# Two sorted expert stages of a decoder: from two halves of 8 groups to segments of 5, 7 and 4 groups

## The chip, the cores and the metric

The kernel runs on one core of a Trainium2 chip. TensorE multiplies matrices, VectorE and ScalarE work on tiles in SBUF and PSUM, GpSimd does small arithmetic and issues the indirect DMAs (scatter and gather of rows), SyncE issues the other DMAs. Each engine runs its own instructions in order, and engines wait for each other by semaphores. The metric is the time of one execution in microseconds (us), the median of three runs.

## The reference

A decoder of four layers works on x, 8192 rows (tokens) of 128 numbers. Every layer adds a self attention, a cross attention and a feed-forward part, each on the layer-normed x. The change touches the feed-forward parts of layers 0 and 3 alone, where a router sends each token to 2 of 8 experts:

```
def _L0_ffn_ref(tgt, Wr, br, W1, b1, W2, b2, gamma, beta):
    logits = jnp.einsum('bsd,ed->bse', tgt, Wr) + br
    top_v, top_i = jax.lax.top_k(logits, 2)
    top_w = jax.nn.softmax(top_v, axis=-1)
    ...
    h = jax.nn.relu(jnp.einsum('bsd,efd->bsef', tgt, W1) + b1)
    o = jnp.einsum('bsef,edf->bsed', h, W2) + b2
    tgt2 = jnp.einsum('bsed,bse->bsd', o, router_w)
    return _layer_norm(tgt + tgt2, gamma, beta)

def _L3_ffn_ref(x, gate_w, w_up, w_down, sg_gate, sg_up, sg_down):
    ...
    for e in range(E):
        y = jax.nn.silu(xf @ wg[e].T) * (xf @ wu[e].T) @ w_down[e].T
        out = out + comb[:, e:e + 1] * y
    shared = jax.nn.silu(xf @ sg_gate.T) * (xf @ sg_up.T) @ sg_down.T
    return (shared + out).reshape(b, t, d)
```

Layer 0 (stage L0f): experts 128 to 512 to 128 with relu, then a layer norm of row plus mixture. Layer 3 (stage L3f): gated experts 128 to 192 to 128, and a shared expert of the same shape that every token passes.

## The kernel before

The kernel runs the twelve parts one after the other, and x stays in SBUF. `sorted_experts_phase` is called for L0f and for L3f (`gated`). It computes only the two chosen experts of each token, by sorting: each row is written twice into a DRAM buffer (`sorted_rows`), at a slot in the room of its expert; then tiles of 256 rows of one expert are loaded, sent through the expert and stored in place; then each token gathers its two results and adds them with its weights. Slots that no token fills keep zeros, which an earlier stage (`alibi_phase`) writes over the whole buffer.

**Units.** A *group* is 4 x 128 tokens; there are 16. They form two *halves* of 8, with a room and a table each. For every expert a half holds a number of rows rounded up to whole tiles, so 8 groups (8192 slots, 32 tiles) may need up to 8 tiles more: 40 tiles a half, 80 in all. The table says for each tile which expert (row 0) and which 256-row block (row 1) it is. PER = 5 buffers hold loaded weights (`wc`), loaded rows (`rt`) and results (`yo`).

**Routing a group.** VectorE makes mean and variance (`norm.stats`), GpSimd the power -0.5 (`norm.pool`), VectorE the normalised rows (L712, `norm.rows`) in one of *two* buffers; TensorE turns them (L724), ScalarE copies them out (L738) and, in L0f, copies the rows to `xn_all` for the sum at the end (L1186). TensorE makes the logits (L1275); VectorE picks the two largest (`choose`), TensorE counts ranks within each expert (L1283 to L1287), VectorE makes the slots (`places`: L1449 `slots`, L1452 `there`, a second copy, in two buffers), and the weights (`weights`). GpSimd then issues eight scatters (L1132, `spread`). The rows of group m+2 wait (`next_rows`) until the scatters of group m have read their buffer.

**Order of the stage.** The *head* routes groups 0 to 7 with nothing beside it and tabulates (`tabulate(0)`); TensorE also routes group 8. Then 40 tiles of the first half run, with one group of the second half routed for every five tiles; then 40 tiles of the second half, with one group of the first half finished for every five tiles. The *tail* finishes groups 8 to 15. In L3f the shared expert runs on groups 0 to 7 within the head's routing and on 8 to 15 in the tail, from turned rows that ScalarE keeps in `later`.

**A tile.** SyncE looks up the expert (L1090) and block (L1091) and issues the load of weights (L1092) and rows (L1093). TensorE turns the rows (L1306), multiplies up (L1336; L1313 and on in L3f), ScalarE makes relu or silu (L1215), VectorE the product (L1489, L3f only), TensorE multiplies down (L1349; L1322 in L3f), VectorE takes the result out of PSUM (`yo`: L1500 in L0f, L1498 in L3f). SyncE waits for that result, looks up its block once more and stores it (L1096, L1097), then loads the tile five places on.

```
                        for i in range(PER):
                            sp.wait_ge(s["y"], here(h_, g, i) + 1)
                            store(here(h_, g, i), i)
                            if inside(h_, g, PER + i):
                                if h_ == 0 and final8(g) and i == 0:
                                    half_sent(1)
                                load(here(h_, g, PER + i), i)
```

**Finishing a group.** GpSimd copies its slots (L1138, `back`) and issues eight gathers (L1143) once all tiles of the half are stored; VectorE adds the gathered rows with their weights (L1527, `sums`, 8 instructions). In L0f mean and variance follow, GpSimd makes the power (L1148, L1150), VectorE scales and adds to x (L1556 to L1563).

**What sets the order.** Every engine's program is written out by hand in these units, with the five-tile loop as its frame (`half_groups`, `each_group`); there is no planner. GpSimd's program is: all spreads of groups 0 to 15, then all gathers.

Of the kernel before, what the change touches and what calls it, by code (L numbers as in the profile page):

```python
# [21 lines left out]
P = 128  # L22
D = 128
# [6 lines left out]
HG = GROUPS // 2  # L30
ROOM = N // 2
ST = 2 * P
PER = 5
HALF_ROWS = 8 * ROOM + HG * PER * ST
# [4 lines left out]
NEG = -3.0e38  # L39

# [16 lines left out]
class Core:  # L57


    def __init__(self, nc, ctx, dram):  # L60
        self.nc, self.ctx, self.dram = nc, ctx, dram
        self.x = self.sb(ctx, "x_resident", [P, TILES, D])
        self.ident = self.sb(ctx, "ident", [P, P])
        self.banks = ctx.enter_context(nc.psum_tensor("banks", [P, 8, 512], F32))

        self.waited = self.sem("waited")
        self.cleared = self.sem("cleared")
        self.zero = self.sb(ctx, "zero", [P, 1024])
        self.sorted = nc.dram_tensor("sorted_rows", [2 * HALF_ROWS, D], F32).ap()
        self.norm_sems = None  # L70
        self.norm_runs = 0
# [34 lines left out]


def final8(g):
    return isinstance(g, int) and g == HG - 1

# [643 lines left out]
def alibi_phase(core):  # L754
# [8 lines left out]
    with ExitStack() as ctx:  # L763
# [15 lines left out]
        with nc.Block("L0a") as block:  # L779
            @block.sync  # L780
            def _(sp):
# [7 lines left out]
                whole = core.sorted.rearrange("(p r) d -> p (r d)", p=P).rearrange("p (a n) -> p a n", n=1024)  # L789
                for n in range(4):  # L790
                    part = whole[:, 21 * n:21 * n + 21, :]
                    sp.dma_start(part, core.zero[:, :].unsqueeze(1).to_broadcast([P, 21, 1024])).then_inc(core.cleared, 16)
# [173 lines left out]
def half_groups(eng, body):  # L966

    body(0, 0)
    body(1, 1)
    with eng.Fori(0, HG // 2 - 2) as j:  # L970
        body(2 * j + 2, 0)
        body(2 * j + 3, 1)
    body(HG - 2, 0)
    body(HG - 1, 1)


def each_group(eng, half, body):

    if half:
        half_groups(eng, body)  # L980
    else:
        for g in range(HG):
            body(g, g % 2)


# [14 lines left out]
def sorted_experts_phase(core, name, gated):  # L1000
# [14 lines left out]
    ALL = 2 * HG * PER  # L1015
    s = sems(core, name, "loaded logits lg ex rank ranked slots total kept x step pool_step scat0 scat1 "
                         "xt xtc up gs h dn y comb var rstd2 table back restored sup sgs sh sdn sy "
                         + " ".join(f"ld{n} st{n}" for n in range(PER)) + " got0 got1")
    CHOOSE, SLOTS, WEIGHTS, TABLE = 8, 4, 3, 10
    ROUTE = CHOOSE + SLOTS + WEIGHTS  # L1020
    END = 1 if gated else 5
    rows_d = core.sorted
    with ExitStack() as ctx:
        sb = lambda n, shape, dt=F32: core.sb(ctx, f"{name}_{n}", shape, dt)
        norm = Norm(core, ctx, name, bufs=2)
# [3 lines left out]
        eoff, steps, tiles = sb("eoff", [P, 2, E]), sb("steps", [P, E, 16]), sb("tiles", [P, HG * PER])  # L1029
# [6 lines left out]
        slots, there, back = sb("slots", [P, 2 * TILES], U32), sb("there", [P, 2, 2 * TPG], U32), sb("back", [P, 2, 2 * TPG], U32)  # L1036
# [3 lines left out]
        m7, m7b = sb("m7", [P, HG * PER, E - 1]), sb("m7b", [P, HG * PER, E - 1])  # L1040
        ek, bk = sb("ek", [P, HG * PER]), sb("bk", [P, HG * PER])
        table = sb("table", [P, 2, ALL], I32)
# [6 lines left out]
        if gated:  # L1049
            gs = sb("gs", [P, 2, WIDE])  # L1050
            ws = sb("ws", [P, WROW])
            later = sb("later", [P, HG, GT])
        else:
            xn = sb("xn_all", [P, TILES, D])
# [4 lines left out]
        side = bank[:, 7, :]  # L1059
        ps_lg, ps_rank, ps_tot = side[:, 0:TPG * E], side[:, 32:32 + TPG * E], side[:, 64:64 + E]  # L1060
        ps_xt, ps_y = bank[:, 1, 0:ST], (bank[:, 2, 0:ST], bank[:, 3, 0:ST])
        ps_up = ((bank[:, 4, :], bank[:, 5, :]), (bank[:, 6, :], bank[:, 0, :]))
        loads = [(wr[:, :], dram["L3f_wr" if gated else "L0_wr"]),
# [12 lines left out]
        def here(h_, g, i):  # L1076

            return HG * PER * h_ + PER * g + i

        def inside(h_, g, i):  # L1080
            return not (h_ == 1 and isinstance(g, int) and g == HG - 1 and i >= PER)

        with nc.Block(name) as block:  # L1083
            @block.sync
            def _(sp):
# [3 lines left out]
                def load(k, n):  # L1089
                    e = sp.value_load(table[0:1, 0, bass.ds(k, 1)], min_val=0, max_val=E - 1)  # L1090
                    b = sp.value_load(table[0:1, 1, bass.ds(k, 1)], min_val=0, max_val=2 * HALF_ROWS // ST - 1)  # L1091
                    sp.dma_start(wc[:, n, :], cat[bass.ds(e, 1), :, :].rearrange("a p n -> p (a n)")).then_inc(s[f"ld{n}"], 16)  # L1092
                    sp.dma_start(rt[:, n, :, :], rows_d[bass.ds(b * ST, ST), :].rearrange("(a p) d -> p a d", p=P)).then_inc(s[f"ld{n}"], 16)  # L1093

                def store(k, n):
                    b = sp.value_load(table[0:1, 1, bass.ds(k, 1)], min_val=0, max_val=2 * HALF_ROWS // ST - 1)  # L1096
                    sp.dma_start(rows_d[bass.ds(b * ST, ST), :].rearrange("(a p) d -> p a d", p=P), yo[:, n, :, :]).then_inc(s[f"st{n}"], 16)  # L1097

                def half_sent(h_):
                    sp.wait_ge(s["table"], h_ + 1)  # L1100
                    for par in range(2):
                        sp.wait_ge(s[f"scat{par}"], 64 * HG * (h_ + 1))

                half_sent(0)
                for i in range(PER):
                    load(i, i)
                for h_ in range(2):
                    def group(g, par):
                        for i in range(PER):
                            sp.wait_ge(s["y"], here(h_, g, i) + 1)  # L1110
                            store(here(h_, g, i), i)
                            if inside(h_, g, PER + i):
                                if h_ == 0 and final8(g) and i == 0:
                                    half_sent(1)
                                load(here(h_, g, PER + i), i)

                    each_group(sp, h_, group)

            @block.gpsimd
            def _(pool):  # L1120
                norm.pool_setup(pool)

                def spread(m, par):
# [3 lines left out]
                    for t in range(TPG):  # L1127
                        if t == 2 and not (isinstance(m, int) and m + 2 >= GROUPS):
                            norm.pool(pool, m + 2)
                            pool.sem_inc(core.waited, 1)  # L1130
# [4 lines left out]
                def gather(m, par):  # L1135

                    pool.wait_ge(s["comb"], from0(m - 1))  # L1137
                    nc.gpsimd.tensor_copy(back[:, par, :], slots[:, bass.ds(2 * TPG * m, 2 * TPG)]).then_inc(s["back"], 1)  # L1138
                    pool.wait_ge(s["back"], m + 1)  # L1139
                    pool.sem_inc(core.waited, 1)  # L1140
                    for t in range(TPG):
                        for c in range(2):
                            nc.gpsimd.indirect_dma_start(yg[:, par, t, c, :], None, rows_d,  # L1143
# [18 lines left out]
                for h_ in range(2):  # L1162
                    stored(h_)
                    if h_ == 0:
                        gather(0, 0)
# [1948 lines left out]
```

## Time and profile before

| what | value |
|---|---|
| median of three runs | 4865.45 us (4858.15 to 4870.6) |
| profiled execution, its own time | 4880.38 us |
| its span | 4878.6 us |
| mean granted TensorE clock | 0.828 |
| TensorE matmul busy | 3566.5 us, 73% |
| VectorE busy | 3015.9 us, 62% |
| ScalarE busy | 1888.4 us, 39% |
| GpSimd busy | 1995.7 us, 41% |
| L0f: rows 0 to 15 routed, tiles, finished | about 475 to 1075 us of the span |
| L3f, to the end of the kernel | about 4287 to 4863 us |

The busy shares are averages over twelve stages. The two stages of the change take some 1176 us of the span, so they are read by windows of the trace: the head (routing alone), the two stretches of tiles, and the tail (finishing alone), each bounded by the first and last instruction of a kind.

### The profile page before, as it was taken

The numbers are of one execution on the slowest core, as the hardware profiler recorded it, in microseconds if no ns is written. First come the engines' busy times: TensorE is split into PE (matmuls) and PEld (weight loads), VectorE is DVE, ScalarE is ACT, GpSimd is POOL, SyncE is SP. The second block draws the span as 40 slices with busy tenths as digits, with TensorE's granted clock in tenths as the row PEclk, the third lists the DMA queues.
The fourth block names the chain that finished last, engine by engine and source line by source line (L and its number), as shares of the span: only waits on it lengthen the run. The fifth ranks groups of instructions, "written<-read, shape, count | busy, mean of one in ns | idle before, by whom it ended". The sixth has DMA issues, their size and how long they took to land. (4 is left out here: it accounts for less than half of the span.)

```text
span 4878.6 us, 118922 instructions
## 1 busy us (share of the span) xinstructions
PE 3566.5 (73%) x43656; PEld 2585.0 (53%) x43656; DVE 3015.9 (62%) x7797; ACT 1888.4 (39%) x3915; POOL 1995.7 (41%) x2077
## 2 busy tenths in 40 slices
PE   5797399809979797999895894205467769978985
PEld 4465288706646575666664663203245546655653
DVE  5797443449979742666664897982145549945433
ACT  2475044407857532333332772002111127723321
POOL 1486534468868521000000782107611123345435
PEclk9898599959989887999997996555578879957997
DMA  9200067610010000000001002203410000004662
GB/s 363 69 15 11 34 212 231 195 33 2 0 37 15 10 0 25 2 2 2 2 2 26 19 13 90 66 23 46 88 30 0 0 12 16 11 28 128 187 196 74
DMA packets 230451, 282.24 MB, mean 58 GB/s; under 512 B 44608, under 2 KB 172032, under 8 KB 229952
## 3 DMA queue, kind: packets, MB, share of 16 engines
q1 hardware_dynamic: 201088, 227.60, 15.5%
q0 software_dynamic: 28832, 44.15, 3.9%
q10 hardware_dynamic: 224, 6.29, 0.4%
q8 instruction: 205, 3.36, 0.3%
q14 instruction: 102, 0.84, 0.1%
HBM read 172.73 MB, written 105.22 MB: 57 GB/s over the span
## 5 line engine op out<-in xcount | busy, mean ns | idle before, releaser
L2194 POOL TENSOR_TENSOR L2a_rt<-L2a_mv,L2a_lift 128x4 f32<-128x4 f32 x16 | 3.2, 198 | 557.5 <-DVE L2a_mv L2451 557.5
L2464 DVE TENSOR_TENSOR L2a_act<-banks,L2a_sig 128x512 f32<-128x512 f32 x128 | 88.5, 691 | 227.6 <-ACT L2a_sig L2258 227.4
L1132 POOL DMA_INDIRECT sorted_rows<-L3f_xn,L3f_there x128 | 124.9, 976 | 156.6 <-DVE L3f_there L1452 110.6
L1132 POOL DMA_INDIRECT sorted_rows<-L0f_xn,L0f_there x128 | 124.9, 976 | 154.9 <-DVE L0f_there L1452 112.6
L2358 PEld LDWEIGHTS banks<-L2a_square,L2a_aT 128*128 128x128 f32 x1024 | 133.2, 196 | 82.8 <-ACT L2a_aT L2262 72.2
L1500 DVE TENSOR_TENSOR L0f_yo<-banks,L0f_wc 128x256 f32<-128x256 f32 x80 | 33.9, 424 | 205.8 <-PE banks L1349 205.6
L1349 PEld LDWEIGHTS banks<-L0f_wc,L0f_h 128*128 128x128 f32 x1280 | 155.4, 192 | 4.1
L1336 PE MATMUL banks<-L0f_xT,L0f_wc 128*128 128x256 f32 x640 | 156.0, 388 | 0.0
L1349 PE MATMUL banks<-L0f_wc,L0f_h 128*128 128x128 f32 x1280 | 155.6, 275 | 0.0
L2344 PE MATMUL banks<-L2a_fold,L2a_xrT 128*128 128x512 f32 x256 | 141.8, 637 | 14.7 <-issue 13.2
L1215 ACT ACTIVATE L0f_h<-banks,L0f_wc 128x256 f32<-128x256 f32 x320 | 132.0, 470 | 48.1 <-PE banks L1336 47.6
L2355 PE MATMUL banks<-L2a_fold,L2a_xrT 128*128 128x512 f32 x256 | 142.5, 639 | 7.8 <-DVE L2a_dh L2474 7.7
L1143 POOL DMA_INDIRECT L0f_yg<-sorted_rows,L0f_back x128 | 125.7, 982 | 49.1 <-issue 35.9
L2358 PE MATMUL banks<-L2a_square,L2a_aT 128*128 128x128 f32 x1024 | 145.3, 286 | 0.0
L1143 POOL DMA_INDIRECT L3f_yg<-sorted_rows,L3f_back x128 | 122.0, 953 | 49.0 <-issue 36.0
L269 POOL TENSOR_TENSOR L1a_sc<-L1a_sc,L1a_mx 128x1024 f32<-128x1024 f32 x64 | 121.8, 1903 | 49.3 <-DVE L1a_mx L571 48.6
L269 POOL TENSOR_TENSOR L2x_sc<-L2x_sc,L2x_mx 128x1024 f32<-128x1024 f32 x64 | 121.8, 1903 | 46.5 <-DVE L2x_mx L571 45.5
L269 POOL TENSOR_TENSOR L0x_sc<-L0x_sc,L0x_mx 128x1024 f32<-128x1024 f32 x64 | 121.9, 1904 | 45.5 <-DVE L0x_mx L571 45.0
L269 POOL TENSOR_TENSOR L1x_sc<-L1x_sc,L1x_mx 128x1024 f32<-128x1024 f32 x64 | 121.8, 1903 | 41.6 <-DVE L1x_mx L571 40.9
L1489 DVE TENSOR_TENSOR L3f_h<-banks,L3f_gs 128x384 f32<-128x384 f32 x80 | 44.4, 555 | 143.9 <-PE banks L1315 129.6
L1336 PEld LDWEIGHTS banks<-L0f_xT,L0f_wc 128*128 128x128 f32 x640 | 118.6, 196 | 13.6
L2819 POOL DMA_INDIRECT L2f_row<-L2f_rows,L2f_idx x64 | 63.2, 987 | 142.6 <-DVE L2f_idx L2921 123.4
(726 smaller groups left out, 11479.5 us busy)
## 6 DMA issues: line engine op xcount, KB each, us to landing
L0f_wc<-in_L_cat SPq DMA_DIRECT2D x80, 578.0 KB
sorted_rows<-zero SPq DMA_DIRECT2D x4, 10752.0 KB, 61.0
L3f_wc<-in_L3f_cat SPq DMA_DIRECT2D x80, 384.0 KB
L0f_rt<-sorted_rows SPq DMA_DIRECT2D x80, 128.0 KB
sorted_rows<-L0f_yo SPq DMA_DIRECT2D x80, 128.0 KB
L3f_rt<-sorted_rows SPq DMA_DIRECT2D x80, 128.0 KB
sorted_rows<-L3f_yo SPq DMA_DIRECT2D x80, 128.0 KB
L0x_kv<-in_ctxT SPq DMA_DIRECT2D x16, 256.0 KB
```

What stands on the lines that cost most here:

```text
L269: nc.gpsimd.tensor_tensor(out3, out3, bc(mx[:, t % TPG, :], 2, SEQ), ALU.subtract).then_inc(s["soft"], 1)
L1132: nc.gpsimd.indirect_dma_start(rows_d, bass.IndirectOffsetOnAxis(there[:, par, 2 * t + c:2 * t + c + 1], 0), norm.xns[par][:, t, :], None) ...
L1143: nc.gpsimd.indirect_dma_start(yg[:, par, t, c, :], None, rows_d, bass.IndirectOffsetOnAxis(back[:, par, 2 * t + c:2 * t + c + 1], 0)).the ...
L1215: last = nc.scalar.activation(h[:, q, ST * f:ST * f + ST], ps_up[q][b][:, ST * (f % 2):ST * (f % 2) + ST], ACT.Relu, bias=wc[:, i % PER, F ...
L1336: last = nc.tensor.matmul(ps_up[q][b][:, ST * (f % 2):ST * (f % 2) + ST], wc[:, n, P * f:P * f + P], xT[:, q, :], start=True, stop=True)
L1349: last = nc.tensor.matmul(ps_y[q][:, P * a:P * a + P], h[:, q, ST * f + P * a:ST * f + P * a + P], wc[:, n, UPW + P * f:UPW + P * f + P], ...
L1489: V.tensor_tensor(h[:, q, :], ps_up[q][1][:, 0:WIDE], gs[:, q, :], ALU.mult).then_inc(s["h"], 1)
L2344: mm(b_hid, xrT[:, t, :], fold[:, 0, HH * half:HH * half + HH, :].rearrange("p h d -> p (h d)"), start=True, stop=True).then_inc(s["hid"], 1)
L2355: mm(b_da, xrT[:, t, :], fold[:, 1, HH * half:HH * half + HH, :].rearrange("p h d -> p (h d)"), start=True, stop=False)
L2358: last = mm(b_da[:, D * j:D * j + D], aT[:, t, HH * half + j, :], square[:, :], start=False, stop=(j == HH - 1))
L2464: V.tensor_tensor(a, b_hid, sig[:, half, :], ALU.mult).then_inc(s["act"], 1)
L2819: nc.gpsimd.indirect_dma_start(row[:, e % DEPTH, :], None, rows_d, bass.IndirectOffsetOnAxis(idx[:, e:e + 1], 0)).then_inc(s[f"got{e % DEP ...
```

## The change

The two halves become three *segments* of 5, 7 and 4 groups, each with its own room in the buffer, its own table part and its own scatter semaphore. A segment of g groups has 4g + 8 tiles: 28, 36 and 24, 88 together, and the buffer grows from 86016 to 88064 rows. Six groups (the first segment and one more) are routed ahead of the tiles; every later one beside tiles that stand in a table by number; `finish_at` places the finishing of the first twelve groups likewise, and four are left for the end:

```
SEGS = (5, 7, 4)
    HEAD = SEGS[0] + 1
    route_at = {3 * n: HEAD + n for n in range(START[2] - HEAD)}
    route_at |= {TILE0[1] + 4 * n: START[2] + n for n in range(GROUPS - START[2])}
    finish_at = {TILE0[1] + 16 + 4 * n: n for n in range(START[1])}
    finish_at |= {TILE0[2] + 2 + 3 * n: START[1] + n for n in range(START[2] - START[1])}
    stream = []
    if gated:
        stream += [-1 - q for q in range(8)]
        between = {3 * n + 1: 4 + n for n in range(4)}
    for k in range(ALL):
        stream.append(k)
        if gated and k in between:
            stream += [-1 - 2 * between[k], -2 - 2 * between[k]]
    if gated:
        stream += [-1 - q for q in range(16, 32)]
```

So groups 6 to 11 start at tiles 0, 3, ... 15, groups 12 to 15 at tiles 28, 32, 36, 40; groups 0 to 4 are finished from tiles 44, 48, ... 60 and groups 5 to 11 from tiles 66, 69, ... 84. A part of the work stands at that tile, one at the next, one at the tile after. In L3f the shared expert's work is cut in items of 256 tokens that pass through the same pipeline as the tiles (`stream`; negative numbers): those of groups 0 to 3 in the head, of groups 4 to 7 between the first tiles, of groups 8 to 15 after the last tile, with the sums of one of the last four groups behind every four items. The turned rows of all groups stay in SBUF in L3f, so `later` and its copies go.

All normalised rows have one buffer, `xn_all`, with a place for each group, and the scatters and gathers read their addresses in `slots`, where they are written once. The two row buffers, the wait of new rows for older scatters, the copies `there` and `back`, and in L0f ScalarE's copy of the rows go:

```
-                            nc.gpsimd.indirect_dma_start(rows_d, bass.IndirectOffsetOnAxis(there[:, par, 2 * t + c:2 * t + c + 1], 0),
-                                                         norm.xns[par][:, t, :], None).then_inc(s[f"scat{par}"], 16)
...
+                            at = 2 * TPG * m + 2 * t + c
+                            nc.gpsimd.indirect_dma_start(rows_d, bass.IndirectOffsetOnAxis(slots[:, at:at + 1], 0), xn[:, TPG * m + t, :],
+                                                         None).then_inc(s[f"scat{SEG[m]}"], 16)
...
+                for m in range(GROUPS):
+                    if m + 2 < GROUPS:
+                        power(m + 2)
+                    spread(m)
+                for m in range(GROUPS):
+                    end(m - 1)
+                    if m in START:
+                        done = TILE0[START.index(m) + 1]
+                        for n in range(PER):
+                            pool.wait_ge(s[f"st{n}"], 16 * len(range(n, done, PER)))
+                        gather(m)
+                    if m + 1 < GROUPS and m + 1 not in START:
+                        gather(m + 1)
+                end(GROUPS - 1)
```

The table holds one word a tile, expert + 8 x block, and SyncE reads the word of a store ahead of its wait:

```
-                    e = sp.value_load(table[0:1, 0, bass.ds(k, 1)], min_val=0, max_val=E - 1)
-                    b = sp.value_load(table[0:1, 1, bass.ds(k, 1)], min_val=0, max_val=2 * HALF_ROWS // ST - 1)
...
+                    v = value(k)
+                    sp.dma_start(wc[:, n, :], cat[bass.ds(v % E, 1), :, :].rearrange("a p n -> p (a n)")).then_inc(s[f"ld{n}"], 16)
+                    sp.dma_start(rt[:, n, :, :], rows_d[bass.ds((v // E) * ST, ST), :].rearrange("(a p) d -> p a d", p=P)).then_inc(s[f"ld{n}"], 16)
...
+                for k in range(ALL):
+                    v = value(k)
+                    sp.wait_ge(s["y"], where[k] + 1)
+                    sp.dma_start(rows_d[bass.ds((v // E) * ST, ST), :].rearrange("(a p) d -> p a d", p=P), yo[:, k % PER, :, :]).then_inc(s[f"st{k % PER}"], 16)
+                    if k + PER < ALL:
+                        if k + PER in TILE0:
+                            sent(TILE0.index(k + PER))
+                        load(k + PER)
```

The loops over groups are written out instead of run by registers. VectorE's program for one item of the stream, after the change:

```
+                    if at[0] is not None:
+                        stats(at[0] + 2)
+                    if at[1] is not None:
+                        normal(at[1] + 1)
+                    if at[2] is not None:
+                        places(at[2])
+                    if i + 1 < len(stream):
+                        gate(i + 1)
+                    result(i)
...
+                    if at[0] is not None:
+                        choose(at[0])
+                    if at[2] is not None:
+                        weights(at[2])
...
+                    if done[0] is not None:
+                        normed(done[0] - 1)
+                    if done[1] is not None:
+                        sums(done[1])
+                    if done[2] is not None:
+                        variance(done[2])
...
+                    if k < 0 and k <= -20 and (-1 - k) % 4 == 3:
+                        sums(LAST + (-1 - k - 16) // 4)
```

The rows that follow are the instructions of one engine in the order of its program; xN is a run of N alike. First SyncE, one tile in the middle of L0f, before (L1096 looks up for the store, L1090 and L1091 for the load; ISA are register operations):

```order
L1096 TENSOR_LOAD L0f_table
L1096 ISA x2
L1097 ISA
L1097 DMA sorted_rows<-L0f_yo 128x2x128
L1090 TENSOR_LOAD L0f_table
L1090 ISA x2
L1091 TENSOR_LOAD L0f_table
L1091 ISA x2
L1092 ISA
L1092 DMA L0f_wc<-in_L_cat 128x1156
L1093 ISA
L1093 DMA L0f_rt<-sorted_rows 128x2x128
```

and the same piece after:

```order
L1106 TENSOR_LOAD L0f_table
L1106 ISA x2
L1126 ISA
L1126 DMA sorted_rows<-L0f_yo 128x2x128
L1106 TENSOR_LOAD L0f_table
L1106 ISA x2
L1112 ISA
L1112 DMA L0f_wc<-in_L_cat 128x1156
L1113 ISA
L1113 DMA L0f_rt<-sorted_rows 128x2x128
```

The wait for the result stands on L1096's look-up before, and behind the look-up (L1126) after; of three look-ups a tile two are left.

Next GpSimd in L0f, where the spreads end and the gathers begin; before:

```order
L1132 DMA sorted_rows<-L0f_xn,L0f_there 86016x128 x16
L1138 COPY L0f_back<-L0f_slots 128x8
L1143 DMA L0f_yg<-sorted_rows,L0f_back 128x128 x8
L1138 COPY L0f_back<-L0f_slots 128x8
L1143 DMA L0f_yg<-sorted_rows,L0f_back 128x128 x8
L1148 TENSOR_TENSOR L0f_rstd<-L0f_mv,L0f_rstd 128x4
L1150 TENSOR_TENSOR L0f_rstd<-L0f_rstd 128x4
```

and after:

```order
L1142 TENSOR_TENSOR L0f_rstd<-L0f_rstd,L0f_lift 128x4
L1151 DMA sorted_rows<-L0f_xn_all,L0f_slots 88064x128 x24
L1162 DMA L0f_yg<-sorted_rows,L0f_slots 128x128 x16
L1169 TENSOR_TENSOR L0f_rstd<-L0f_mv,L0f_lift 128x4
L1171 TENSOR_TENSOR L0f_rstd<-L0f_rstd,L0f_lift 128x4
L1162 DMA L0f_yg<-sorted_rows,L0f_slots 128x128 x8
```

The first gathers still stand behind the spread of group 15; the copies into `back` are gone. Group 15 has its place beside tile 42 now, where the finishing of group 0 starts at tile 44.

Last VectorE in L3f, from the end of one group's choice to its places; before (L1489 is the product of a tile's gate, L1498 its result, L712 the next group's rows):

```order
L1434 TENSOR_TENSOR L3f_dl<-L3f_l 128x4
L1489 TENSOR_TENSOR L3f_h<-banks,L3f_gs 128x384
L1498 COPY L3f_yo<-banks 128x256
L712 TENSOR_SCALAR L3f_xn<-x_resident,L3f_mv,L3f_rstd 128x128 x4
L1489 TENSOR_TENSOR L3f_h<-banks,L3f_gs 128x384
L1498 COPY L3f_yo<-banks 128x256
L1441 TENSOR_TENSOR L3f_rank<-banks,L3f_eoff 128x32
```

and after (L1480 is the product, L1492 a shared item's addition to x):

```order
L1432 TENSOR_TENSOR L3f_dl<-L3f_l 128x4
L1413 TENSOR_SCALAR L3f_xn_all<-x_resident,L3f_mv,L3f_rstd 128x128 x4
L1480 TENSOR_TENSOR L3f_h<-banks,L3f_gs 128x384
L1498 COPY L3f_yo<-banks 128x256
L1480 TENSOR_TENSOR L3f_h<-banks,L3f_gs 128x384
L1492 TENSOR_TENSOR x_resident<-x_resident,banks 128x256
L1480 TENSOR_TENSOR L3f_h<-banks,L3f_gs 128x384
L1492 TENSOR_TENSOR x_resident<-x_resident,banks 128x256
L1438 TENSOR_TENSOR L3f_rank<-banks,L3f_eoff 128x32
```

The next group's rows move ahead of the product and the result of a tile, and two items of the shared expert pass between choice and places.

## Rows read from the trace of the kernel before

**Rows 1.** Busy time of the engines by stretch; granted clock, DMA share and GB/s last.

```profile
core 0: us, PE busy (x) PEld busy (x) DVE busy (x) ACT busy (x) POOL busy (x), PEclk, DMA share, GB/s
633.00:788.00 155.00, 153.79 (x1103) 145.39 (x1101) 62.77 (x273) 81.69 (x204) 60.51 (x66) 1.00 0.73 220
800.00:960.00 160.00, 151.34 (x1027) 139.34 (x1025) 64.40 (x219) 78.78 (x194) 73.17 (x86) 1.00 0.77 227
4289.00:4431.00 142.00, 110.18 (x497) 79.24 (x497) 77.18 (x338) 34.70 (x48) 72.12 (x80) 0.61 0.08 28
4455.00:4600.00 145.00, 137.73 (x954) 96.39 (x954) 82.14 (x309) 57.51 (x106) 60.48 (x66) 0.96 0.63 188
4616.00:4765.00 149.00, 126.25 (x833) 82.44 (x831) 54.85 (x141) 32.04 (x74) 61.61 (x71) 0.98 0.65 190
4765.00:4862.00 97.00, 63.73 (x320) 41.62 (x320) 32.89 (x96) 12.17 (x23) 62.84 (x72) 0.72 0.17 45
```

**Rows 2.** Result tiles: count, duration ns min/median/max, first and last start us.

```profile
L1500 DVE TENSOR_TENSOR L0f_yo<-banks,L0f_wc x38: 417/425/426, 632.6 to 788.2; 128x256 f32<-128x256 f32 x38
L1500 DVE TENSOR_TENSOR L0f_yo<-banks,L0f_wc x41: 415/425/425, 799.8 to 959.4; 128x256 f32<-128x256 f32 x41
L1498 DVE COPY L3f_yo<-banks x36: 415/424/425, 4454.3 to 4593.2; 128x256 f32<-128x256 f32 x36
L1498 DVE COPY L3f_yo<-banks x41: 418/425/426, 4611.2 to 4764.4; 128x256 f32<-128x256 f32 x41
```

**Rows 3.** Slots and scatters of the heads; who waited (us, times).

```profile
L1132 POOL DMA_INDIRECT sorted_rows<-L0f_xn,L0f_there x57: 952/959/1187, 489.0 to 599.8; - x57
L1452 DVE CAST L0f_there<-L0f_slotf x8: 164/165/166, 487.9 to 598.8; 128x8 uint32<-128x8 f32 x8
  DVE L0f_xn L712: 41.9, 7
L1452 DVE CAST L3f_there<-L3f_slotf x8: 162/164/166, 4303.8 to 4422.4; 128x8 uint32<-128x8 f32 x8
```

**Rows 4.** Timeline of L0f's head: start, us, engine, line, idle before.

```profile
499.56 0.96 POOL L1132 DMA_INDIRECT sorted_rows<-L0f_xn,L0f_there  x1 [0.30 <-issue]
501.87 1.11 DVE L712 TENSOR_SCALAR L0f_xn<-x_resident,L0f_mv,L0f_rstd 128x128 f32<-128x128 f32 x4 [6.32 <-DMA sorted_rows<-L0f_xn,L0f_there]
```

**Rows 5.** Table look-ups of SyncE, both stages.

```profile
L1090 SPq TENSOR_LOAD <-L0f_table x80: 264/273/476, 612.3 to 943.5; - x80
L1090 SPq TENSOR_LOAD <-L3f_table x80: 262/273/398, 4436.0 to 4749.9; - x80
L1091 SPq TENSOR_LOAD <-L3f_table x80: 260/325/743, 4436.6 to 4750.5; - x80
L1096 SPq TENSOR_LOAD <-L3f_table x80: 262/269/424, 4454.8 to 4764.9; - x80
```

**Rows 6.** Timeline of SyncE, one cycle in L3f's second half.

```profile
4649.66 0.40 SPq L1097 DMA_DIRECT2D sorted_rows<-L3f_yo  x1
4651.58 0.35 SPq L1092 DMA_DIRECT2D L3f_wc<-in_L3f_cat  x1
4653.28 0.40 SPq L1097 DMA_DIRECT2D sorted_rows<-L3f_yo  x1
```

**Rows 7.** Gather and sum instructions of the tails.

```profile
L1138 POOL COPY L0f_back<-L0f_slots x8: 179/180/194, 963.9 to 1050.3; 128x8 uint32<-128x8 uint32 x4, 128x8 uint32 x4
L1138 POOL COPY L3f_back<-L3f_slots x8: 189/198/208, 4768.8 to 4846.3; 128x8 uint32<-128x8 uint32 x4, 128x8 uint32 x4
L1527 DVE SCALAR_TENSOR_TENSOR x_resident<-L3f_yg,L3f_wt,x_resident x64: 337/347/353, 4781.2 to 4860.8; 128x128 f32<-128x128 f32 x32, 128x128 f32 x32
```

**Rows 8.** Waits of TensorE for row loads: us, times, longest; L3f, then L0f.

```profile
PE banks L1306 <- DMA L3f_rt<-sorted_rows: 20.5, 24, 2.3
PE banks L1306 <- DMA L0f_rt<-sorted_rows: 6.8, 12, 1.6
```

More of the change, by code:

```diff
@@ L39, with seg_tiles, seg_rows @@
 NEG = -3.0e38
+def seg_tiles(groups):
+    return 2 * groups * GT // ST + 8
+def seg_rows(groups):
+    return 8 * groups * GT + seg_tiles(groups) * ST
+SORTED_ROWS = sum(seg_rows(g) for g in SEGS)
 class Chain:
@@ L1074, in sorted_experts_phase, with ends, offset @@
         cat = dram["L3f_cat" if gated else "L0_cat"]
[L1076 to L1081, printed above, removed]
+        def ends(m):
+            return m + 1 in START
+        def offset(at, k, off):
+            return at.get(k - off)
         with nc.Block(name) as block:
@@ L1105, in _, with value @@
[L1105 to L1117, printed above, removed]
+                def value(k):
+                    return sp.value_load(table[0:1, k:k + 1], min_val=0, max_val=SORTED_ROWS // ST * E - 1)
@@ new lines, in _ @@
+                turn_group(0)
+                for m in range(HEAD):
+                    logits(m)
+                    turn_group(m + 1)
+                    if gated and m < 4:
+                        up(2 * m)
+                        up(2 * m + 1)
+                    ranks(m)
+                    if ends(m):
+                        totals(m)
+                    if gated and m < 4:
+                        down(2 * m)
+                        down(2 * m + 1)
+                pe.wait_ge(s["slots"], HEAD)
@@ L1450, in places @@
[L1450 to L1456 removed]
+                    V.tensor_copy(slots[:, 2 * TPG * m:2 * TPG * m + 2 * TPG], slotf[:, :, :].rearrange("p t c -> p (t c)")).then_inc(s["slots"], 1)
@@ new lines, in _ @@
+                position = [0]
+                stats(0)
+                stats(1)
+                normal(0)
+                for m in range(HEAD):
+                    normal(m + 1)
+                    stats(m + 2)
+                    choose(m)
+                    if gated and m < 4:
+                        gate(2 * m)
+                        gate(2 * m + 1)
+                    places(m)
+                    weights(m)
+                    if ends(m):
+                        tabulate(m)
+                    if gated and m < 4:
+                        result(2 * m)
+                        result(2 * m + 1)
@@ L1646, in sorted_experts_phase @@
+                if not gated:
+                    for m in range(LAST, GROUPS):
+                        normed(m - 1)
+                        sums(m)
+                        variance(m)
+                    normed(GROUPS - 1)
     retire(core, s)
```

750 lines of the change are left out of this document (312 added, 438 removed).

## The prediction

> **What bounds the kernel now.** I began with the stage table [rows 1], cut at the two sorted expert stages, L0f and L3f. Between 633 and 788 us, TensorE is busy 153.79 of 155 us at clock 1.00: L0f's tiles are bound by TensorE. L3f's second half of tiles is not: 126.25 of 149 us. In L3f's head (4289 to 4431) TensorE is busy 110.18 of 142 us at clock 0.61, a chain and no full engine.
>
> The results of the tiles give the pace [rows 2]: 37 intervals in 155.6 us and 40 in 159.6 us for L0f, 35 in 138.9 us and 40 in 153.2 us for L3f. The heads come next [rows 3]: slots appear every 15.84 us in L0f (487.9 to 598.8, 7 steps) and every 16.94 us in L3f. In L0f the normalised rows waited 41.9 us, 7 times, for scatters that still read the two buffers. The timeline shows why [rows 3, 4]: GpSimd issues a group's eight scatters and its power step from 489.0 to 500.52 (499.56 + 0.96), 11.5 us, and VectorE starts the next rows only at 501.87.
>
> SyncE's own rows come last [rows 5, 6]. In L3f's second half one store follows the other after 3.62 us (4649.66 to 4653.28), while a tile costs TensorE 126.25/38.9 = 3.25 us (149 of 153.2 us hold 38.9 of 40 tiles). Three look-ups in the table, 0.27 to 0.33 us each, stand in that cycle; from the end of the store's issue (4650.06) to the weights' (4651.58) two of them with their register work take 1.52 us, 0.76 each. TensorE accordingly waits 20.5 us for row loads there, against 6.8 us in L0f [rows 8].
>
> **L0f, part by part.** *Head.* The rows have one buffer for all groups and the slots are read where they are written, so no scatter holds up the next group. GpSimd's 11.5 us remain. The first look-up came 12.5 us after the eighth spread began (599.8 to 612.3); now it follows the fifth: 489.0 + 4 x 11.5 + 12.5 = 547.5, so -64.8 us. The other end is three groups at the old pace, -47.5. From look-up to first result TensorE does the same as before (612.3 to 632.6).
>
> *Tiles.* Each segment has eight tiles of padding, so 88 replace 80. A tile costs TensorE 151.34/40 = 3.78 us; a routed group (155.6 - 37 x 3.78)/7 = 2.25; a finished group (159.6 - 40 x 3.78)/8 = 1.05. From first to last result: 87 x 3.78 + 10 x 2.25 + 12 x 1.05 = 364.0. A stall is added. All spreads precede all gathers in GpSimd's queue; slots 15 appear with tile 42, so the first sums need about 10.5 us of spreading and 12.4 us from the gather to its first sum (4768.8 to 4781.2, [rows 7]), some 23 us, while VectorE arrives there after four tiles, some 17. One tile is double-buffered; I take 5 us, ends 0 and 12. With 5 us for loads below: 374.0 against 326.8, +47.2.
>
> *Tail.* Four groups are left instead of eight; each costs (1050.3 - 963.9)/7 = 12.34 us [rows 7], -49.4; if GpSimd enters the tail one group late, -37.
>
> **L3f, part by part.** *Head.* Four of the six groups carry shared-expert work. The nearest row is TensorE's own work, 110.18/8 = 13.8 us a group, longer than GpSimd's 11.5. From the first slots to the look-up there were 132.2 us; now 4 x 13.8 + 13.6 = 68.8, -63.4. The ends are 11.5 us (-72.6) and the old 16.94 (-50.8).
>
> *Tiles.* Eight shared items join 88 tiles, giving 95 intervals. Routing cost (138.9 - 35 x 3.25)/7 = 3.6 us and finishing (153.2 - 20.5 - 40 x 3.25)/8 = 0.34, waits for loads taken out. 95 x 3.25 + 10 x 3.6 + 12 x 0.34 = 348.9. The stall before the first sums is 7 us with shorter tiles, and 2 more at the third segment, whose first gather follows the last store of the second. The order shows the new rows (1.11 us, [rows 4]) ahead of the gate instead of behind the result: ten times, half hidden, 5 us, ends 0 and 11.
>
> *Loads.* SyncE now reads the table before it waits for the result and once instead of twice after it. That removes two of the three look-ups between a result and the next loads, 1.52 us of the 3.62, or 1.1 if splitting the word costs half of one back, and the cycle falls below TensorE's 3.25. Most of the waits in L3f go. Against this, scatters and gathers come every 3 or 4 tiles instead of every 5, with the DMA share already 0.63 to 0.77 [rows 1]. I keep 8 us of waits in L3f and add 5 in L0f, near the 6.8 of L0f's second half. The ends for both stages are 0 and 0.51 us (20.5/40) on all 176 tiles, 90 us. L3f's tiles become 348.9 + 9 + 5 + 8 = 370.9 against 310.1, +60.8.
>
> A rule speaks against this term. The Trainium skill (DMA: Bandwidth & Descriptors, Issuing engines are not separate DMA queues) says that DMAs of SyncE and GpSimd run on the same 16 DMA engines and interleave, so the denser scatters would delay the loads; the waits of 6.8 and 20.5 us beside gathers agree as far as they go. By the rule alone the result is the rival of late loads below.
>
> *Tail.* Before, 96.8 us from the last result (4764.4) to the last sum (4860.8 + 0.35). Now 16 shared items stream with the gathers beside them: 16 x 3.25 = 52, 3 us of waiting for the first gather, 2.8 for the last eight sums of 0.347; 58, so -39. If two items still take a gather's (4846.3 - 4768.8)/7 = 11.07 us, 8 x 11.07, only -8.
>
> **The sum.** L0f: -64.8 + 47.2 - 49.4 = -67.0. L3f: -63.4 + 60.8 - 39 = -41.6. Together -108.6 us. The rest of the program is the same work; the cleared buffer grows from 86016 to 88064 rows, long before anyone reads it, and I cost it at nothing. The profiled execution took 4880.38 us (span 4878.6), 14.9 above the median of 4865.45; the difference carries over: 4757 us.
>
> GpSimd's scatters cost 0.959 us, 1.187 at most, beside VectorE's work [rows 3]. The Trainium skill (SBUF — State Buffer, SBUF: two separate sides) warns that VectorE's two-port modes lock GpSimd out while it writes descriptors; by the rule more scatters beside VectorE's row scaling would be slow, yet the row shows 0.23 us at the worst, so the sum stays.
>
> **The rivals.**
> *Late loads.* The scatters and gathers delay the tile loads in both stages as in L3f's second half: 90 us instead of my 13. For it: the DMA share of 0.77. Against: the loads are issued over 1 us earlier, and L0f's first half held scatters with TensorE busy 99%. Time: 4757 + 77 = 4834.
>
> *The segments do not join.* A segment's scatters land after SyncE asks for its first tiles, as at the old half, where two results took 11.6 us (788.2 to 799.8). Price: up to one spread, 11.5 us, at two joints in two stages, 46: 4803. Against: group 11 gets its slots at tile 17, its load is asked for after tile 23.
>
> *Better.* No waits for loads (-13), no stalls (-14), the L3f head at GpSimd's pace (-9), the new rows hidden (-5): 4716. For it: SyncE's cycle was the limit in L3f.
>
> *Slower.* VectorE works in order, and routing and finishing fall wholly on the path of the tiles now that they come every three tiles. VectorE's share per routed group is (62.77 - 37 x 0.425)/7 = 6.7 us, per finished group (64.40 - 40 x 0.425)/8 = 5.9 in L0f and 8 x 0.347 = 2.8 in L3f [rows 1, 2, 7]. All exposed, L0f pays 138 instead of 35 and L3f 101 instead of 45: +159, that is 4916. It decides once 69% of those 159 us are exposed. Against: TensorE is busy 99% beside the same routing, and one tile of slack is double-buffered.
>
> **How the numbers follow.** My forecast (4725 to 4785) 0.50, better 0.19, late loads 0.17, segments 0.08, slower 0.06. What a measurement here can tell from no change is 0.3%, some 15 us. Late loads at its worst end reaches no change. So faster 0.92, same 0.03, slower 0.05. The range takes in better and nearly all of late loads: 4708 to 4828.
>
> **What the changed profile would show.** L0f's eight-deep wait of the rows for scatters is gone, slots are about 11.5 us apart and the first look-up stands near 547; L0f's 88 results span some 374 us; L3f's stores follow each other in about 3.3 us where nothing else is due, and TensorE's wait for its row loads falls well below 20 us; the last result of L0f is followed by some 66 us, that of L3f's tiles by some 58. I am wrong if the tile stages grow by much over 100 us together, if VectorE stands idle for gathers more than a few times, or if the heads keep 16 us a group.

## The result and the profile after

The kernel after takes 4661.9 us (median of four runs, 4656.59 to 4672.89) against 4864.29: a ratio of 0.9587, 95% interval 0.9565 to 0.9608, 202 us less. The forecast was 108.6 us less, 4757, with a range of 4708 to 4828; the time lies 46 us below it.

In the two profiled executions (spans 4878.6 and 4658.8) the first and last instruction of each stage show where the 219.8 us went (17 more than between the medians, as the profiled execution before was 16 above its median): L0f 607.0 to 522.0 us, L3f 581.1 to 500.9, and L2a, the memory stage of layer 2, whose code is the same in both, 729.9 to 676.7. The nine others and the joints between stages make 1.4 us together.

The results of the tiles after, all of L0f, six of it between two routed groups, all of L3f and six of it between two finished groups (counts, ns, first and last start; compare [rows 2]):

```profile
L1500 DVE TENSOR_TENSOR L0f_yo<-banks,L0f_wc x88: 390/424/426, 567.1 to 929.3; 128x256 f32<-128x256 f32 x88
L1500 DVE TENSOR_TENSOR L0f_yo<-banks,L0f_wc x6: 423/424/425, 664.0 to 682.7; 128x256 f32<-128x256 f32 x6
L1498 DVE COPY L3f_yo<-banks x88: 408/423/426, 4239.8 to 4592.7; 128x256 f32<-128x256 f32 x88
L1498 DVE COPY L3f_yo<-banks x6: 424/425/426, 4502.1 to 4517.8; 128x256 f32<-128x256 f32 x6
```

L0f's 88 results span 362.2 us (forecast 374.0), L3f's 352.9 (370.9). Six results in 18.7 us are 3.74 us a tile in L0f; six in 15.7 are 3.14 in L3f, where the second half before had 3.83 (153.2/40).

Slots and first look-ups of both heads, after (compare [rows 3, 5]):

```profile
L1445 DVE CAST L0f_slots<-L0f_slotf x5: 170/261/271, 489.8 to 533.8; 128x8 uint32<-128x8 f32 x5
L1106 SPq TENSOR_LOAD <-L0f_table x176: 263/273/587, 548.4 to 928.6; - x176
L1445 DVE CAST L3f_slots<-L3f_slotf x5: 170/171/193, 4165.7 to 4209.9; 128x8 uint32<-128x8 f32 x5
L1106 SPq TENSOR_LOAD <-L3f_table x176: 262/273/519, 4224.8 to 4592.3; - x176
```

From slots to slots are 11.0 us in L0f and 11.05 in L3f, GpSimd's pace in both; the look-up comes 58.6 and 59.1 us after the first slots (forecast 547.5 - 487.9 = 59.6, and 68.8).

Windows after, columns as in [rows 1]: L0f's tiles, L3f's head, its last tiles, its tail:

```profile
640.00:745.00 105.00, 104.14 (x745) 98.45 (x744) 37.98 (x157) 52.42 (x136) 33.37 (x36) 1.00 0.73 228
4166.00:4225.00 59.00, 37.66 (x242) 29.57 (x241) 43.57 (x194) 14.59 (x22) 46.12 (x50) 0.79 0.12 45
4520.00:4593.00 73.00, 69.28 (x474) 45.66 (x474) 36.15 (x100) 17.85 (x41) 49.71 (x53) 1.00 0.76 218
4593.00:4642.00 49.00, 43.97 (x307) 28.93 (x306) 23.60 (x64) 7.35 (x15) 30.31 (x32) 1.00 0.17 48
```

In these windows TensorE is busy 99% in L0f, as in its first half before, and 95% in L3f's last tiles, where it was 85%. The granted clock in L3f's head is 0.79 instead of 0.61, means between the levels of 1.2 GHz (0.50) and 2.4 GHz (1.00).

Waits in the two tile stages after, from the first result to the last (us, times, longest; [rows 8] are the second halves alone):

```profile
PE banks L1301 <- DMA L0f_rt<-sorted_rows: 9.7, 11, 4.1
DVE L0f_acc L1518 <- DMA L0f_yg<-sorted_rows,L0f_slots: 9.7, 2, 8.2
PE banks L1301 <- DMA L3f_rt<-sorted_rows: 8.3, 11, 1.4
DVE x_resident L1518 <- DMA L3f_yg<-sorted_rows,L3f_slots: 16.7, 6, 9.3
```

TensorE waits 9.7 and 8.3 us for row loads. VectorE waits for gathers twice in L0f and six times in L3f; the longest waits, 8.2 and 9.3 us, are for the first gathers of each stage.

The last instructions of both stages:

```profile
L1544 DVE TENSOR_TENSOR x_resident<-x_resident,L0f_acc x5: 691/692/693, 933.2 to 990.2; 128x512 f32<-128x512 f32 x5
L1518 DVE SCALAR_TENSOR_TENSOR x_resident<-L3f_yg,L3f_wt,x_resident x32: 340/346/356, 4607.2 to 4641.0; 128x128 f32<-128x128 f32 x32
```

From the last result to the end: 61.6 us in L0f (115.1 before; forecast some 66) and 48.7 in L3f (96.8; forecast 58).

### The profile page after: what moved, and what is told of

It is laid out like the page before. It is cut to its first block and busy times, and to the rows that moved or that the text cites. A ratio compares the mean times of both kernels' runs of the same rounds, so it can differ in the third digit from the quotient of the medians.

```text
span 4658.8 us, 118376 instructions
## 1 busy us (share of the span) xinstructions
PE 3528.7 (76%) x44040; PEld 2570.0 (55%) x44040; DVE 3018.0 (65%) x7767; ACT 1882.4 (40%) x3937; POOL 1991.8 (43%) x2045
## 5 line engine op out<-in xcount | busy, mean ns | idle before, releaser
L1151 POOL DMA_INDIRECT sorted_rows<-L3f_xn_all,L3f_slots x128 | 125.3, 979 | 113.6 <-DVE L3f_slots L1445 78.2
L1341 PE MATMUL banks<-L0f_wc,L0f_h 128*128 128x128 f32 x1408 | 172.9, 276 | 1.2 <-DVE L0f_yo L1500 1.2
L1341 PEld LDWEIGHTS banks<-L0f_wc,L0f_h 128*128 128x128 f32 x1408 | 169.9, 192 | 5.0 <-ACT L0f_h L1225 1.6
L1325 PE MATMUL banks<-L0f_xT,L0f_wc 128*128 128x256 f32 x704 | 170.5, 386 | 0.0
L1151 POOL DMA_INDIRECT sorted_rows<-L0f_xn_all,L0f_slots x128 | 125.0, 976 | 96.6 <-DVE L0f_slots L1445 61.2
L1225 ACT ACTIVATE L0f_h<-banks,L0f_wc 128x256 f32<-128x256 f32 x352 | 143.0, 471 | 42.1 <-PE banks L1325 41.9
L1480 DVE TENSOR_TENSOR L3f_h<-banks,L3f_gs 128x384 f32<-128x384 f32 x120 | 66.3, 554 | 144.3 <-PE banks L1321 104.1
L1162 POOL DMA_INDIRECT L3f_yg<-sorted_rows,L3f_slots x128 | 121.5, 950 | 74.8 <-issue 39.9
L1162 POOL DMA_INDIRECT L0f_yg<-sorted_rows,L0f_slots x128 | 128.8, 1006 | 45.1 <-issue 42.9
L2309 PE MATMUL banks<-L2a_fold,L2a_xrT 128*128 128x512 f32 x256 | 138.1, 621 | 10.3 <-DVE L2a_dh L2428 10.1
L1325 PEld LDWEIGHTS banks<-L0f_xT,L0f_wc 128*128 128x128 f32 x704 | 129.7, 194 | 14.5
L2773 POOL DMA_INDIRECT L2f_row<-L2f_rows,L2f_idx x64 | 63.2, 988 | 142.7 <-DVE L2f_idx L2875 123.5
```

The costliest lines, as they stand in the source:

```text
L1162: nc.gpsimd.indirect_dma_start(yg[:, m % 2, t, c, :], None, rows_d, bass.IndirectOffsetOnAxis(slots[:, at:at + 1], 0)).then_inc(s[f"got{m ...
L1225: last = nc.scalar.activation(h[:, q, ST * f:ST * f + ST], ps_up[q][b][:, ST * (f % 2):ST * (f % 2) + ST], ACT.Relu, bias=wc[:, stream[i] ...
L1325: last = nc.tensor.matmul(ps_up[q][b][:, ST * (f % 2):ST * (f % 2) + ST], w[:, P * f:P * f + P], src, start=True, stop=True)
L1341: last = nc.tensor.matmul(out[:, P * a:P * a + P], h[:, q, ST * f + P * a:ST * f + P * a + P], w[:, UPW + P * f:UPW + P * f + P], start=(f ...
L1480: V.tensor_tensor(h[:, q, :], ps_up[q][1][:, 0:WIDE], gs[:, q, :], ALU.mult).then_inc(s["h"], 1)
L2309: mm(b_da, xrT[:, t, :], fold[:, 1, HH * half:HH * half + HH, :].rearrange("p h d -> p (h d)"), start=True, stop=False)
```

## The experiments

**The loop of L2a.** L2a's work is a loop. Below are the transfers that fetch instructions (queue q8), TensorE's idle time for which the profile shows no cause (`issue`), and a window over whole passes of the loop; before, then after:

```profile
q8 instruction: 43, 0.70, 0.8%
PE banks L2382 <- issue: 22.8, 5, 4.8
PE banks L2344 <- issue: 11.3, 5, 2.5
2062.00:2483.00 421.00, 384.09 (x3596) 269.87 (x3600) 267.40 (x718) 147.32 (x396) 38.76 (x70) 0.95 0.01 2
```

```profile
q8 instruction: 1, 0.02, 0.0%
PE banks L2309 <- DVE L2a_dh L2428: 7.9, 24, 0.4
1979.00:2434.00 455.00, 447.07 (x4340) 314.07 (x4328) 318.73 (x863) 176.92 (x480) 46.49 (x84) 1.00 0.00 0
```

Before, the instruction queue moves 43 packets in five passes, TensorE stops in each for 4.6 and 2.3 us at two places, and the mean granted clock is 0.95. A pass lasts 85 us (the loop's closing branches stand at 2059.5 and 2483.7, five passes apart). After, one packet comes in six passes, nothing stops, the clock is 1.00, and a pass lasts 76.0 (1978.8 to 2434.8). So the loop's instructions are fetched anew in each pass before and are kept after. A stop also costs clock: before, behind the two stops of one pass (4.8 and 2.5 us, the second ending at 2068.2), TensorE works at 0.50 until 2074:

```profile
2070.00:2074.00 4.00, 4.00 (x15) 2.94 (x14) 3.04 (x8) 1.26 (x3) 0.00 (x0) 0.50 0.00 0
2074.00:2080.00 6.00, 6.00 (x78) 4.58 (x77) 4.43 (x12) 2.25 (x6) 0.00 (x0) 1.00 0.00 0
```

The loop is the same 1564 instructions; by my count of the compiled programs, which no trace shows, it begins at instruction 184 of a block of 256 before, and at 219 after. Three kernels put increments of a semaphore where TensorE idles behind L0f's last tile, 35 and 256 in the kernel before and 221 in the kernel after:

```
+                for _ in range(35):
+                    pe.sem_inc(core.waited, 1)
```

> The kernel before with 35 semaphore increments added on TensorE after its last matmul of L0f, where it idles; nothing else. Theory A (code position): a pass of L2a's loop takes 85 us in the kernel before and 76 us after because TensorE's program is fetched anew in every pass (47 instruction packets of 16 KB between 2062 and 2500 us before, one after), and that hangs on where the loop's first instruction stands in the program counted in packets of 256 instructions of 64 bytes: 184 before, 219 after. With 35 more it stands at 219: the loop passes take 76 us, L2a 677 instead of 730 us, the whole some 53 us less than before, about 4811. Rival B (L2a is faster through something that the new expert stage leaves behind: clock, buffers, data): no change, 4864 give or take 10.

Measured 4816.89 (0.9898, 0.9882 to 0.9915): 47 us less. The same views of it:

```profile
DMA packets 0, 0.00 MB, mean 0 GB/s; under 512 B 0, under 2 KB 0, under 8 KB 0
PE banks L2358 <- DVE L2a_dh L2477: 8.0, 24, 0.4
2068.00:2500.00 432.00, 423.95 (x4118) 297.86 (x4116) 304.71 (x828) 167.69 (x456) 43.45 (x79) 1.00 0.00 0
```

> The kernel before with 256 semaphore increments on TensorE at the same place. Theory A: the loop's first instruction stands at 184 again, one whole packet later, so a pass takes 85 us and the time is that of before, 4864 give or take 10. Rival C (any additional instructions, or the pause, cure the loop): some 53 us less, as with 35.

Measured 4865.34 (0.9998, 0.9984 to 1.0011), and the packets and stops are there:

```profile
q8 instruction: 43, 0.70, 0.8%
PE banks L2385 <- issue: 23.3, 5, 4.9
2062.00:2480.00 418.00, 382.64 (x3583) 268.54 (x3584) 266.31 (x717) 147.32 (x396) 38.76 (x70) 0.95 0.01 2
```

> The kernel after with 221 semaphore increments on TensorE after its last matmul of L0f. Theory A: the loop of L2a stands at 184 as in the kernel before, its passes take 85 instead of 76 us and instruction packets come in every pass: some 53 us more than after, about 4715. Rival B: no change, 4662.

Measured 4723.5, 61.6 us more than after; L2a takes 731.2 us:

```profile
q8 instruction: 43, 0.70, 0.8%
PE banks L2339 <- issue: 23.1, 5, 4.8
1985.00:2400.00 415.00, 379.19 (x3572) 266.27 (x3573) 263.47 (x707) 146.05 (x393) 38.75 (x70) 0.95 0.01 2
```

Position alone turns the fetches on and off: a shift of 35 ends them, a shift of 256 leaves them, and 221 behind the 35 that the change makes brings them back. B and C fall. The Trainium skill (Runtime: NRT & Kernel Launch, Instruction fetch mechanics) says that code is refilled in blocks of 16 KiB, 256 instructions, and that a taken branch whose target is not in the current window of two pages forces a fetch before execution goes on. The packets agree with the block: 0.70 MB/43 is 16 KB. The window does not: after, a loop of 1564 instructions, over six blocks, jumps back without a packet, and the measurement decides. Where between 184 and 219 the edge lies was not tried, and why the place matters to a loop of this length stays open.

**SyncE's look-ups.** In the kernel after, the look-ups of before put back: two for a tile's load, and the store's behind the wait for the result. The second run makes the opposite edit in the kernel before, with one word a tile in its table. The edit of the first:

```
                     v = value(k)
+                    u = value(k)
...
+                    sp.wait_ge(s["y"], where[k] + 1)
                     v = value(k)
-                    sp.wait_ge(s["y"], where[k] + 1)
```

> The kernel after with the three look-ups of before: the store's behind the wait for the result, and two for each load. Theory S (SyncE's cycle set the pace of L3f's tiles, as the prediction says): the stores of L3f follow each other in about 3.6 instead of 3.1 us, TensorE waits some 20 us or more for row loads, and L3f's tiles take 35 to 45 us longer; L0f, with 3.73 us a tile, loses under 10. About 4705. Rival: DMA time rather than SyncE's cycle was late, and the look-ups are hidden five tiles deep: within 10 us of the kernel after.

Measured 4701.82, 39.9 us more. Its L3f results, and TensorE's wait for their rows:

```profile
L1499 DVE COPY L3f_yo<-banks x88: 414/425/425, 4256.7 to 4632.2; 128x256 f32<-128x256 f32 x88
PE banks L1302 <- DMA L3f_rt<-sorted_rows: 35.7, 40, 8.2
```

The tiles take 375.5 us instead of 352.9. The wait, counted over the whole stage with the first tile's load, is 35.7 us, where the kernel after has 17.9. L0f lost 13.6 us, more than the theory had.

> The kernel before with the one-word table alone: SyncE reads the store's word ahead of its wait for the result and one word for each load; halves, buffers and order as before. Theory S: L3f's second half goes from 3.83 to about 3.4 us a tile, TensorE's 20.5 us of waiting for row loads there mostly go, some 15 to 25 us in L3f; L0f gains 5 to 12. About 4835. Rival (the 40 us that the look-ups cost in the kernel after belong to its denser scatters and gathers): less than 12 us.

Measured 4822.87 (0.9918, 0.9901 to 0.9935), 39.3 us less than the 4862.17 of its comparison:

```profile
L1497 DVE COPY L3f_yo<-banks x80: 411/425/426, 4425.2 to 4705.6; 128x256 f32<-128x256 f32 x80
PE banks L1305 <- DMA L3f_rt<-sorted_rows: 9.4, 11, 2.5
```

The 80 results take 280.4 us instead of 310.1, and of 30.3 us of waits in the whole stage 9.4 are left. The price of the look-ups is as high without the denser scatters, so the rival falls.

**Segments.** `SEGS = (8, 8)`, with `finish_at = {TILE0[1] + 2 + 5 * n: n ...}` and nine groups in the head:

> The kernel after with two segments of 8 groups (80 tiles; nine groups routed ahead, seven beside tiles 0, 5, ... 30, groups 0 to 7 finished from tiles 42, 47, ... 77, eight finished in the tail; in L3f the sums of one group after every two items). Theory G (the segments give most of the gain of the expert stages): L0f's first look-up comes 3 x 11.5 = 34.5 us later, its tiles take 79 x 3.73 + 7 x 2.4 + 8 x 0.8 = 318 instead of 362 us, its tail four times 12.3 us more, +40 together; L3f +34.5, about -30 and +41, +45: about 4745. Rival H (the gain is from the look-ups, the row buffer and the shared items in the stream, and the segments only trade padding tiles for head and tail): within 20 us of the kernel after.

Measured 4729.58, 67.7 us more: L0f 558.1 us, L3f 536.8, 36 more each, as theory G has it, a little less than its sums.

```profile
L1498 DVE TENSOR_TENSOR L0f_yo<-banks,L0f_wc x80: 391/424/426, 598.1 to 915.6; 128x256 f32<-128x256 f32 x80
L1104 SPq TENSOR_LOAD <-L0f_table x160: 262/273/574, 580.6 to 914.1; - x160
```

The look-up comes 92.9 us after the first slots (487.7), 34.3 later than with five groups, and the 80 results take 317.5 us, as worked out.

> The kernel after with both two segments of 8 and the three look-ups. If the two gains add, 67.7 and 39.9 us, then 4769.5, and the 47 us to the kernel before with its L2a loop moved (4816.9) are left for the rest of the change: one buffer of rows with the rows made earlier, and the shared items in the stream. If SyncE's cycle matters only where scatters and gathers are dense, the look-ups cost less here and the time is near 4745.

Measured 4778.87: with segments of 8 the look-ups cost 49.3 us instead of 39.9, so the gains add but for 9 us. To the kernel before with its L2a loop moved (4816.89) 38 us are left; they are a difference of runs, for the rows' buffer, the new order of VectorE and the shared items together.

**The wait of the rows.**

```
                     dve.wait_ge(s["rstd"], m + 1)
+                    if m > 1:
+                        dve.wait_ge(s[f"scat{SEG[m - 2]}"], 16 * 2 * TPG * (m - 1 - START[SEG[m - 2]]))
```

> The kernel after with the old wait put back: the normalised rows of group m wait for the scatters of group m-2, as if there were two buffers of rows. Theory R (the prediction's): slots come every 11.5 us because no row waits for scatters; with the wait the steps of the head go back to some 15.8 us in L0f and more than 13 in L3f, and the first look-ups come 13 to 20 us later in each stage: about 4690. Rival: VectorE now makes the rows a group ahead of the choice, so that the wait is over before it is asked for: within 6 us of the kernel after.

Measured 4764.67, 102.8 us more, nearly four times the 28 that the theory had. VectorE's wait in L0f's head, and the look-up:

```profile
DVE L0f_xn_all L1415 <- DMA sorted_rows<-L0f_xn_all,L0f_slots: 57.0, 6, 12.0
L1106 SPq TENSOR_LOAD <-L0f_table x176: 262/273/521, 580.9 to 973.0; - x176
```

The first slots are at 485.6, so the look-up comes 95.3 us after them. Rows are now made *ahead* of the next choice, so a wait at them holds up choice, slots and next scatters in a ring: slots come every 20.7 us (485.6, 506.6, 527.3), where before they came every 15.84 with the same wait behind the choice. In this order the rows need the single buffer; what the buffer would give alone in the order before was not run.

**The stop at the first gathers.** Results of L0f around it in the kernel after, and VectorE's first sum:

```profile
L1500 DVE TENSOR_TENSOR L0f_yo<-banks,L0f_wc x7: 390/423/425, 755.3 to 786.6; 128x256 f32<-128x256 f32 x7
767.61 1.14 DVE L1518 SCALAR_TENSOR_TENSOR L0f_acc<-L0f_yg,L0f_wt,L0f_xn_all 128x128 f32<-128x128 f32 x4 [8.17 <-DMA L0f_yg<-sorted_rows,L0f_slots]
```

Seven results take 31.3 us; VectorE waits 8.17 us for the first gathers. Gathers of groups 0 and 1 put ahead of the last two spreads:

```
+                    if m == GROUPS - 2:
...
+                        gather(0)
+                    if m == GROUPS - 1:
+                        gather(1)
                     spread(m)
```

> The kernel after with the gathers of group 0 ahead of the spread of group 14 on GpSimd and those of group 1 ahead of the spread of group 15. Theory P (the first sums stall VectorE and then TensorE, since the gathers stand behind all spreads): the stop of some 9 us at tiles 45 to 48 of either stage goes, and the last spreads are still in time for tile 64: 14 to 18 us less than after, about 4645. Rival: the later spreads delay what stands behind them and the stop moves to the next gathers: no change.

Measured 4653.07, 8.8 us less; nine results stand in the same stretch:

```profile
L1506 DVE TENSOR_TENSOR L0f_yo<-banks,L0f_wc x9: 424/424/425, 756.9 to 788.4; 128x256 f32<-128x256 f32 x9
```

The stop is gone. L0f takes 511.4 us and L3f 492.8, in the profiles 18.7 less for both, yet the median shows 8.8 of the 14 to 18 us, and its interval (0.9546 to 0.9578) overlaps with that of after. Some 6 us come back at the end of L0f, where the next stage waits for GpSimd's closing instructions; in the kernel after, then here:

```profile
POOL L1a_vbd L282 <- POOLq L757: 4.5, 1, 4.5
POOL L1a_vbd L282 <- POOLq L757: 10.3, 1, 10.3
```

The next stage begins 7.0 us after L0f's last instruction instead of 1.1. Why is not shown; the two versions under "Beyond the kernel after", which keep this edit, have the same 10.3.

The other edit leaves the gathers and finishes groups 0 to 4 three tiles later:

```
-    finish_at = {TILE0[1] + 16 + 4 * n: n for n in range(START[1])}
+    finish_at = {TILE0[1] + 19 + 4 * n: n for n in range(START[1])}
```

> The kernel after with the finishing of groups 0 to 4 three tiles later (tiles 47 to 63 instead of 44 to 60). Theory P: VectorE no longer arrives before the gathers, the stops at tiles 45 to 48 go, 14 to 18 us less. Rival: GpSimd is late for the following groups instead, since a gather waits for the sums of two groups earlier, and the end comes later: no gain.

Measured 4655.74 (0.957, 0.9554 to 0.9586), not told apart from after: L3f is 4.9 us shorter, L0f 1.0 longer, with 18.3 of the 20.1 us that VectorE waits for gathers in the whole stage left. There the rival holds.

**Beyond the kernel after.** Two versions on top of the moved gathers. The first finishes groups 5 to 11 a tile later; the second has that edit too and moves shared-expert items of group 5 into the head of L3f:

```
-    finish_at |= {TILE0[2] + 2 + 3 * n: START[1] + n for n in range(START[2] - START[1])}
+    finish_at |= {TILE0[2] + 3 + 3 * n: START[1] + n for n in range(START[2] - START[1])}
...
-        stream += [-1 - q for q in range(8)]
-        between = {3 * n + 1: 4 + n for n in range(4)}
+        stream += [-1 - q for q in (0, 1, 2, 3, 4, 5, 6, 7, 10, 11)]
+        between = {1: 4, 7: 6, 10: 7}
```

> The kernel after with the gathers of groups 0 and 1 ahead of the last two spreads, and the finishing of groups 5 to 11 one tile later (tiles 67 to 85). Theory P: VectorE no longer waits for the gathers at the third segment either: 3 to 6 us less than the reordered gathers alone (4653), about 4648. Rival: the same work ends one tile later and the tail grows by as much: no change to 4653.

Measured 4650.82 (0.9565, 0.955 to 0.958): no difference from the gathers alone can be told.

> As the run before, and in L3f the shared expert of group 5 runs in the head, behind the table of the first segment, instead of between the tiles. Theory T (TensorE is idle there while the first tiles are loaded, 15 us from look-up to first result): two items of 3.1 us leave the stream, up to 6 us less, about 4643. Rival: the items stand ahead of the first tile's matmuls and it waits for them: no change or some us more.

Measured 4639.53 (0.9541, 0.9525 to 0.9558), 22 us less than the kernel after and clear of it. Against the run before it L3f is 3.3 us shorter in the profiles (494.3 to 491.0); the intervals overlap.

## Why the prediction was wrong, point by point

- **"The rest of the program is the same work."** This step put the time outside the range. The work is the same; its place in TensorE's program is not. The new stages moved L2a's loop, by my count by 35 instructions modulo 256, and such a move gave 47 to 62 us in the runs and 53 in the profiles; the prediction had nothing for it. With the loop at its old place the change takes 4723.5, inside the range. The two changed stages missed by as much: in the profiles they gave 165.2 us instead of 108.6, by the terms that follow.
- **L0f's head**, -64.8: measured 58.6 for 124.4, -65.8, by the pace foreseen.
- **L0f's tiles**, +47.2: measured +35.4. A tile took 3.74 instead of 3.78, a routed group 2.4 instead of 2.25 (from 567.1 to 755.3, 44 intervals: (188.2 - 44 x 3.74)/10), a finished group 0.4 instead of 1.05 (from 786.6 to 929.3, 37 intervals: (142.7 - 37 x 3.74)/11). The stop took 8.9 us instead of 5 (31.3 - 6 x 3.74). With the 5 us set aside for loads, of which nothing shows beyond these terms, that is -3.5 + 1.1 - 8.3 + 3.9 - 5 = -11.8, all of the miss.
- **L0f's tail**, -49.4: measured -53.5.
- **L3f's head**, -63.4: measured -73.1. I took the nearest row, TensorE's 13.8 us a group, but that was read at a clock of 0.61; at 0.79 TensorE needs 37.66 us in 59, and GpSimd sets the pace. That is about the end of the bounds that I named (-72.6).
- **L3f's tiles**, +60.8: measured +42.8. The 3.25 us a tile were read from a half in which TensorE waited and its clock was 0.98; a free tile takes 3.14, which is 10 us on 95 intervals. The rest, some 8 us, no run takes apart; for rows and loads I had set 13.
- **Loads.** The mechanism was right and its size too small: I priced the look-ups by the 20.5 us that TensorE waited in one half; alone they give 39.3 us, over both stages and all halves.
- **L3f's tail**, -39: measured -48.1. A shared item has no rows to load and turn: 43.97 us of TensorE for 16 are 2.75 each, not 3.25.
- **The rivals.** *Late loads* did not come: 9.7 and 8.3 us of waits. *Segments do not join*: TensorE's longest wait for rows was 4.1 us. *Slower* did not come. *Better* (4716) is 7.5 us from the change with L2a's loop at its old place (4723.5), but of its conditions only the head at GpSimd's pace is shown: 18 us of waits for loads and the stop of 8.9 us in L0f were there. That its time fits is in part luck. Of my signs of being wrong one came near: VectorE's six waits for gathers in L3f, 16.7 us together.

## What to carry to other kernels

A change that adds or drops instructions moves every loop behind it in its engine's program; where the trace shows instruction packets and idle time without a releaser in each pass of a long loop, its place is a term of the sum, and here 35 idle instructions mended it. A stage's price per tile should be read where nothing waits and at the clock that the new order will have, not as a mean over a stretch with waits. A wait costs by what stands behind it on its engine: beside GpSimd's 11.0 us a group, the same wait cost 4.8 us a group behind the choice (15.84) and 9.7 ahead of it (20.7).

## What the runs showed that I had not expected

The loop's fetches cost twice: 7 us of stops in a pass of 85, and 2 more while the granted clock stood at 0.50 behind them, a mean of 0.95 instead of 1.00. Fetches were all or nothing: 43 packets in five passes at one position, none in 432 us at another 35 instructions on.
